# First attention of a two-layer macaron kernel: sixteen two-head steps become twelve four-head steps, and two weight splits move into the projections

**Trace summary.** One profiled execution on the slowest core, in us unless ns is written; L12 is line 12 of the kernel. 1 busy time (PEld: TensorE's weight loads), 2 busy tenths in 40 slices (PEclk: granted clock), 3 DMA queues, 4 the chain that ended last, 5 costly groups with the idle time before them and its releaser, 6 DMA issues. The chain is left out here.

```text
span 1104.2 us, 21104 instructions
## 1 busy us (share of the span) xinstructions
PE 990.7 (90%) x7858; PEld 671.4 (61%) x7896; DVE 751.4 (68%) x1865; ACT 585.7 (53%) x1167; POOL 399.0 (36%) x261
## 2 busy tenths in 40 slices
PE   5999679899889998889989879999999999999697
PEld 3787413333333333478867657777787777777586
DVE  7757977687878775154468747776767767777644
ACT  6442406566666666544256445555656555566264
POOL 3102210315522531000025216655556556566254
PEclk9999759899999989989989999999999999999898
DMA  4011434414541401022010000000000000000001
GB/s 106 4 77 40 146 55 84 88 44 71 97 75 49 88 26 69 1 77 74 3 38 1 1 1 2 2 1 1 2 1 2 1 2 1 1 1 2 1 1 39
DMA packets 25184, 37.95 MB, mean 34 GB/s; under 512 B 3001, under 2 KB 20905, under 8 KB 23561
## 3 DMA queue, kind: packets, MB, share of 16 engines
q1 hardware_dynamic: 25080, 36.59, 14.1%
HBM read 30.53 MB, written 5.85 MB: 33 GB/s over the span
## 5 line engine op out<-in xcount | busy, mean ns | idle before, releaser
L798 POOL TENSOR_SCALAR P<-P,rec 128x1024 f32<-128x1024 f32 (+7 forms) x128 | 220.2, 1726 | 175.5 <-DVE rec L1847 175.5
L922 ACT ACTIVATE PT<-bank 128x512 f32<-128x512 f32 (+2 forms) x320 | 159.8, 554 | 88.1 <-PE bank L1270 65.8
L1707 DVE CUSTOM_DVE_ANT_0 bank<-bank,stripS 128x128 f32<-128x128 f32 (+1 forms) x224 | 130.0, 606 | 33.7 <-PE bank L1212 32.4
L1433 PE MATMUL pair<-KH,QH 128*128 128x512 f16 (+3 forms) x576 | 115.8, 328 | 16.6 <-ACT P L988 13.8
L988 ACT ACTIVATE P<-pair,nm 128x1024 f32<-128x1024 f32 (+7 forms) x128 | 95.6, 747 | 56.1 <-DVE nm L1826 56.0
L1474 PE MATMUL bank<-PT,VH 128*128 128x128 f16 x1728 | 117.2, 219 | 0.1
L1212 PE MATMUL bank<-KT,QT 96*128 96x128 bf16 (+1 forms) x336 | 104.5, 341 | 11.2 <-DVE MX L1707 8.8
L1474 PEld LDWEIGHTS bank<-PT,VH 128*128 128x128 f16 x1728 | 107.0, 98 | 2.9 <-DVE PT L1855 0.2
L1855 DVE TENSOR_TENSOR PT<-bank,PT 128x384 f16<-128x384 f32 (+1 forms) x192 | 99.8, 548 | 11.7 <-ACT PT L806 11.7
L1254 PE MATMUL bank<-QT,KT 128*128 128x512 bf16 (+3 forms) x346 | 93.2, 326 | 15.4 <-ACT PT L922 10.7
L1822 DVE TENSOR_REDUCE mx<-pair 128x1 f32<-128x1024 f32 (+7 forms) x128 | 95.8, 748 | 10.7 <-PE pair L1435 10.7
(11 more groups left out here) (181 smaller groups left out, 1960.6 us busy)
## 6 DMA issues: line engine op xcount, KB each, us to landing
KT<-qk_dram SPq DMA_DIRECT2D x21, 192.0 KB
stripS<-band_rows SPq DMA_DIRECT2D x28, 128.0 KB, 2.1
qk_dram<-parts SPq DMA_DIRECT2D x12, 256.0 KB, 2.1
stripT<-seq_dram SPq DMA_DIRECT2D x27, 88.0 KB, 8.9
q_raw<-w_gu SPq DMA_DIRECT2D x4, 512.0 KB, 10.8
w_raw<-w_dense SPq DMA_DIRECT2D x2, 1024.0 KB, 7.0
w_raw<-w_q SPq DMA_DIRECT2D x2, 1024.0 KB, 4.8
QT<-qk_dram SPq DMA_DIRECT2D x14, 128.0 KB
```

Source lines behind the costliest of these rows:

```text
L798: pool.tensor_scalar(rows, rows, rec1[:, m % 4:m % 4 + 1], None, ALU.mult).then_inc(s["pn"], 1)
L922: act.activation(PT[:, jb % 2, h0 + hs[0]:h0 + hs[-1] + 1, o:o + ni], src, ACT.Exp).then_inc(s["s2_exp"], 1)
L1433: ins = pe.matmul(out, QH1[:, h % 2, l, P * ib:P * (ib + 1)], KH1[:, r, h // (H1 // GR), HALF * c:HALF * c + nj], start=(i == 0), stop=(i ...
L1707: dve.tensor_tensor_reduce(out, out, stripS[:, h, HALF - nj:HALF], 1.0, LOWEST, ALU.add, ALU.max, mx).then_inc(s["s1_max"], 1)
```

**Timings so far.**

| | before |
|---|---|
| time, median of 3 | 1098.7 us (1098.09 to 1098.98) |
| profiled execution: own time, span | 1106.05 us, 1104.2 us |
| PE busy | 990.7 us, 90% of the span |
| PE weight loads busy | 671.4 us, 61% |
| DVE busy | 751.4 us, 68% |
| ACT busy | 585.7 us, 53% |
| POOL busy | 399.0 us, 36% |
| mean granted TensorE clock | 0.957 of full speed |

**Computes.**

```python
def _L0_attn_ref(hidden_states, Wq, Wk, Wv, Wo, learnable_bias, softmax_offset):
    ...
    scores = jnp.einsum('bhid,bhjd->bhij', q, k) * scale
    in_band = causal & (diag < MAX_BIAS_LENGTH)
    bias = jnp.where(in_band, learnable_bias[:, jnp.clip(diag, 0, MAX_BIAS_LENGTH - 1)], 0.0)
    scores = scores + bias[None]
    scores = jnp.where(causal[None, None], scores, -jnp.inf)
    off = softmax_offset[None, :, None]
    m = jnp.maximum(jnp.max(scores, axis=-1), off)
    p = jnp.exp(scores - m[..., None])
    denom = jnp.sum(p, axis=-1) + jnp.exp(off - m)
    out = jnp.einsum('bhij,bhjd->bhid', p, v) / denom[..., None]
    ...
x = x + 0.5 * _L0_ffn_ref(_layernorm(x), ...)
x = x + _L0_attn_ref(_layernorm(x), ...)
x = x + 0.5 * _L0_ffn_ref(_layernorm(x), ...)
x = x + 0.5 * _L1_ffn_ref(_layernorm(x), ...)
x = x + _L1_attn_ref(_layernorm(x), w_q, w_kv, w_dense)
x = x + 0.5 * _L1_ffn_ref(_layernorm(x), ...)
```

**Modification.** The second look of a group now goes in 12 units: the first half of the queries with key blocks 0 to 3, then the second half with key blocks 0 to 7, all four heads together. It has four banks for its scores (2, 3, 4, 6) where it had three, and one accumulator (bank 7), used by the two halves in turn, where it had two. `PT` holds four units instead of two key blocks, at the same size. In a unit PE issues the four (or two) score tiles with first looks between them, then all bands of the unit, then one first look, then the values of the unit before, then what is left of the first looks. The lead of the first look over the second grows from 12 to 16 tiles (4 to 12 for the first group), and the transpositions of maxima and outputs move to other places. Of the second attention's weights the keys' and values' piece is now the third of five; the two query pieces are split beside steps 8 and 10 of the projections, which wait for them at step 14.

```diff
-        PT = z("PT", [P, 2, GH, S], F32)
+        PT = z("PT", [P, 4, GH, HALF], F32)
...
-            out = []
-            for b, i0, ni in reversed(tiles2(jb)):
-                out += [(b, i0, ni, (0, 1))] if 2 * ni <= HALF else [(b, i0, ni, (0,)), (b, i0, ni, (1,))]
-            return out
-        first2 = [sum(2 * len(score_tiles(j)) for j in range(jb)) for jb in range(TB + 1)]
-        N2 = first2[TB]
-        LEAD, LEAD_FIRST = 12, 4
-        PER_STEP = [[4, 4, 4, 4, 4, 4, 4, 4, 3, 3, 3, 3, 3, 3, 3, 3]]
-        PER_STEP += [[2, 2, 3, 3, 3, 3, 3, 3, 3, 3, 3, 3, 3, 3, 4, 4]] * (NG - 1)
-        assert sum(PER_STEP[0]) == GH * N1 + LEAD - LEAD_FIRST and sum(PER_STEP[1]) == GH * N1
+        UNITS2 = [(half, jb) for half in range(2) for jb in range(4 * half + 4)]
+        NU = len(UNITS2)
+        def unit_columns(u):
+            half, jb = UNITS2[u]
+            i0 = max(HALF * half, P * jb)
+            return i0, HALF * (half + 1) - i0
+        def score_tiles(u):
+            i0, ni = unit_columns(u)
+            return [(0, 1), (2, 3)] if 2 * ni <= HALF else [(0,), (1,), (2,), (3,)]
+        first2 = [sum(len(score_tiles(v)) for v in range(u)) for u in range(NU + 1)]
+        N2 = first2[NU]
+        LEAD, LEAD_FIRST = 16, 12
+        PER_UNIT = [[5, 4, 3, 3, 5, 5, 5, 5, 5, 5, 4, 3]]
+        PER_UNIT += [[5, 4, 3, 2, 5, 5, 5, 5, 5, 4, 3, 2]] * (NG - 1)
...
-        TURNS = {2: ("o", -1, 0), 3: ("o", -1, 1), 7: ("m", 1, 0), 13: ("m", 1, 1)}
-        def turn(g, st):
-            kind, d, h = TURNS.get(st, (None, -NG, 0))
+        TURNS = {1: ("o", -1, 1), 3: ("m", 1, 0), 5: ("o", 0, 0), 8: ("m", 1, 1)}
...
+        SCORE_BANKS = (2, 3, 4, 6)
+        def score_bank(i2):
+            return bank[SCORE_BANKS[i2 % 4]]
+        ACC = 7
...
-            if c < 4:
-                return WQ1[:, part, c - 2, :]
-            return WKV1[:, part, :, :].rearrange("p k n -> p (k n)")
+            if c == 2:
+                return WKV1[:, part, :, :].rearrange("p k n -> p (k n)")
+            return WQ1[:, part, c - 3, :]
+        QUERY_WEIGHTS_AT = {8: 3, 10: 4}
...
+                        n = NU * g + u
+                        i0, ni = unit_columns(u)
+                        if n >= 4:
+                            act.wait_ge(s["pv"], n - 3)
+                        for k, hs in enumerate(score_tiles(u)):
+                            i2 = at_s2(g, u, k)
                             act.wait_ge(s["s2"], i2 + 1)
-                            if TB * g + jb >= 2:
-                                act.wait_ge(s["pv"], TB * g + jb - 1)
-                            o = i0 - jb * P
-                            src = bank[2 + i2 % 3][:, 0:len(hs) * ni].rearrange("p (h n) -> p h n", h=len(hs))
-                            act.activation(PT[:, jb % 2, h0 + hs[0]:h0 + hs[-1] + 1, o:o + ni], src, ACT.Exp).then_inc(s["s2_exp"], 1)
-                        if st == 0 and g:
-                            outputs(g - 1)
-                        use = turn(g, st)
+                            src = score_bank(i2)[:, 0:len(hs) * ni].rearrange("p (h n) -> p h n", h=len(hs))
+                            act.activation(PT[:, n % 4, hs[0]:hs[-1] + 1, 0:ni], src, ACT.Exp).then_inc(s["s2_exp"], 1)
+                            if k == 1 and UNITS2[u][1] == 0 and n:
+                                output_copy(n)
...
+            def output_copy(n):
+                g, half = (n - 1) // NU, UNITS2[(n - 1) % NU][0]
+                act.wait_ge(s["pv"], n)
                 if g:
-                    act.wait_ge(s["otr"], 2 * g)
-                for b in range(2):
-                    copy(oS[:, HALF * b:HALF * (b + 1)], bank[6 + b]).then_inc(s["acc_ev"], 1)
+                    act.wait_ge(s["otr"], 2 * (g - 1) + half + 1)
+                copy(oS[:, HALF * half:HALF * (half + 1)], bank[ACC]).then_inc(s["acc_ev"], 1)
...
+                    if t in QUERY_WEIGHTS_AT:
+                        layer1_weights(QUERY_WEIGHTS_AT[t])
...
-                if t in (1, 4, 7):
-                    layer1_weights(2 + t // 3)
+                if t == 4:
+                    layer1_weights(2)
...
+            def look2(g, u, k):
+                i0, ni = unit_columns(u)
+                i2 = at_s2(g, u, k)
+                if u == 0 and k == 0:
+                    for half in range(2):
+                        pe.wait_ge(m_in[half], 32 * (g + 1))
+                if i2 >= 4:
+                    pe.wait_ge(s["s2_exp"], i2 - 3)
                 else:
                     pe.wait_ge(s["s1_max"], GH * N1)
-                for j, h in enumerate(hs):
-                    ins = pe.matmul(bank[2 + i2 % 3][:, ni * j:ni * (j + 1)], KT3[:, g % 3, h0 + h, P * jb:P * (jb + 1)],
-                                    queries(g)[:, h0 + h, i0:i0 + ni], start=(j == 0), stop=True, skip_group_check=True)
-                if band_of(i0, ni, jb)[0] <= 0:
+                    pe.wait_ge(s["m_ev"], 1)
+                jb = UNITS2[u][1]
+                for j, h in enumerate(score_tiles(u)[k]):
+                    ins = pe.matmul(score_bank(i2)[:, ni * j:ni * (j + 1)], KT3[:, g % 3, h, P * jb:P * (jb + 1)],
+                                    queries(g)[:, h, i0:i0 + ni], start=(j == 0), stop=True, skip_group_check=True)
+                if band_of(u)[0] <= 0:
...
+            def look2_bands(g, u):
+                if u == 0:
                     pe.wait_ge(strip_t[g % 2], 48 * (g // 2 + 1))
-                b, i0, ni, hs = score_tiles(jb)[k]
-                n, at = band_of(i0, ni, jb)
+                i0, ni = unit_columns(u)
+                n, at = band_of(u)
                 if n > 0:
-                    for j, h in enumerate(hs):
-                        for q in range(4):
-                            rows = slice(STRIP_ROWS * q, STRIP_ROWS * (q + 1))
-                            first = STRIP_ROWS * (3 - q) + at
-                            ins = pe.matmul(bank[2 + at_s2(g, jb, h0, k) % 3][rows, ni * j:ni * j + n], flipb[:, :],
-                                            stripT[:, g % 2, h0 + h, first:first + n], start=False, stop=True, skip_group_check=True)
-                    ins.then_inc(s["s2"], 1)
-            def values(g, jb, half):
-                b, i0, ni = [t for t in tiles2(jb) if t[0] == half][0]
-                pe.wait_ge(s["s2_exp"], N2 * g + first2[jb + 1])
+                    for k, hs in enumerate(score_tiles(u)):
+                        for j, h in enumerate(hs):
+                            for q in range(4):
+                                rows = slice(STRIP_ROWS * q, STRIP_ROWS * (q + 1))
+                                first = STRIP_ROWS * (3 - q) + at
+                                ins = pe.matmul(score_bank(at_s2(g, u, k))[rows, ni * j:ni * j + n], flipb[:, :],
+                                                stripT[:, g % 2, h, first:first + n], start=False, stop=True, skip_group_check=True)
+                        ins.then_inc(s["s2"], 1)
+            def values(n):
+                if n < 0:
+                    return
+                g, u = n // NU, n % NU
+                half, jb = UNITS2[u]
+                i0, ni = unit_columns(u)
+                pe.wait_ge(s["s2_exp"], N2 * g + first2[u + 1])
+                if u == 0:
+                    pe.wait_ge(s["vst"], g + 1)
                 if jb == 0:
-                    pe.wait_ge(s["vst"], g + 1)
-                    if g:
-                        pe.wait_ge(s["acc_ev"], 2 * g)
+                    if n:
+                        pe.wait_ge(s["acc_ev"], 2 * g + half)
                     else:
                         pe.wait_ge(s["m_ev"], 2)
                 for h in range(GH):
-                    o = i0 - jb * P
-                    ins = pe.matmul(bank[6 + b][32 * h:32 * (h + 1), i0 - HALF * b:i0 - HALF * b + ni], V32[:, g % 2, jb, h, :],
-                                    PT[:, jb % 2, h, o:o + ni], start=(jb == 0), stop=True, skip_group_check=True)
-                if half == 1:
-                    ins.then_inc(s["pv"], 1)
-            def values_at(g, st):
-                jb = st // 2 - 1
-                if jb < 0:
-                    g, jb = g - 1, TB - 1
-                halves = [t[0] for t in tiles2(jb)]
-                if g >= 0 and (len(halves) == 2 or st % 2 == 0):
-                    values(g, jb, halves[st % 2])
+                    ins = pe.matmul(bank[ACC][32 * h:32 * (h + 1), i0 - HALF * half:i0 - HALF * half + ni], V32[:, g % 2, jb, h, :],
+                                    PT[:, n % 4, h, 0:ni], start=(jb == 0), stop=True, skip_group_check=True)
+                ins.then_inc(s["pv"], 1)
...
-                    for st in range(2 * TB):
-                        jb, h = st // 2, 2 * (st % 2)
-                        ahead = look1_at(g, st)
-                        n = len(score_tiles(jb))
-                        for k in range(n):
-                            look2(g, jb, h, k)
+                    for u in range(NU):
```

(134 more changed lines are left out.)

**Predicted.** PE was taken to set the pace in the first attention, its idle time there the most that can be won. Minus 9 (idle) plus 6 (turns) minus 3 plus 2 (weights) gave minus 4 us: 1094.5 us, range 1081 to 1109.

**Outcome.** The edit hardly moved the run time (-0.23%).

The changed kernel took 1096.1 us (median of 20 runs, 1093.47 to 1098.64), the kernel before in the same 20 rounds 1098.39 us: a ratio of 0.9977, 95% interval 0.9966 to 0.9988. It is faster by 2.3 us, in the forecast direction and range, with about half the forecast size (4.2 us).

The account below looks back on a forecast made before the run.

Parts of the forecast that it names:

- The weights: Feed-forward and projections: moving two query splits saves about 3 us; step 14 of the projections may wait 2 us.
- PE's idle time in the attention: First attention: fourth score bank, longer lead and later transposition win half of PE's some 19 us idle, minus 9 us.
- The turns: First attention: 42 changes between full and 32-column products a group, not 32, at 0.1 us each; plus 6 us.
- The feared other side: First attention: exponentials wait for a unit's bands, 0.3 us lost in each of nine units; near 1110 us; slower 0.35.

**Why the prediction was right, and what made up its size.**

**Main cause of the outcome.** The 2.3 us came with the move of the two query-weight pieces, not with the attention: the move alone, on the attention of before, took 1096.96 us against 1098.68 (ratio 0.9979, interval 0.9963 to 0.9996), the new attention alone 1099.13 us (ratio 1.0001, interval 0.9981 to 1.0021). In the traces the attention's loop took 296.3 us with the new attention alone and 296.1 with the move alone. The new attention won waits and gave them back, in turns of PE between full (128-column) and 32-column products and in a new wait at its start.

Of the forecast 4 us the attention was to bring 3 (9 won, 6 lost) and the weights 1 (3 won, 2 lost). The weights did as forecast, or better; the attention brought nothing that the runs show. That the time came out on the forecast side is due to the smaller term, and in that it was luck.

**PE's idle time in the attention.** The forecast was that PE sets the pace and that half of its idle time, 9 us, can be won by a fourth score bank and a longer lead. The direction was right, the size too high: in a steady group of four heads at the full clock PE's idle time fell from 3.4 to 2.4 us, and in the whole loop from 28.5 (299.8 less 271.3 busy) to 25.0 us (296.0 less 271.0). With the 3.9 us of the new wait at the start set aside, and the 0.9 us that stood there before, the loop won 28.5 - 0.9 - 25.0 + 3.9 = 6.5 us. The loop was taken as 240 us with 19 us idle; it is 300 us long with 28.5, so that the share won is a quarter and not a half. Which of the fourth bank, the longer lead and the moved transpositions won it was not separated.

**The turns.** The forecast counted 32 turns a group before and 42 after, ten more in each of eight groups, and took 0.1 us for one, less what hides in waits, plus 6 us in all. The price held. With the first look (the scores that give the row maxima) between bands and values taken out of the changed kernel, 24 turns were left in a steady group, the kernel took 1088.07 us (ratio 0.9895 to the kernel before) and four groups 140.9 instead of 148.6 us: 0.11 us a turn. With such a look put into the kernel before, it took 1107.09 us against 1099.16, and four groups 156.9 instead of 151.8 us: 0.07 us a turn. The cost stands for the most part in PE's busy time, not in its waits. The count did not hold: the weight loads of all eight groups have 256 turns before and 306 after, 50 more and not 80, since the last group has no first looks left (24 turns against 32) and the seventh has as many as before. At 0.07 to 0.11 us that is 3.5 to 5.5 us. Read directly it is less: in a steady group at the full clock PE is busy 34.3 us before and 34.7 after, 0.04 us for each of ten more turns; what offset the rest was not separated.

**The weights.** The forecast was 3 us won in the feed-forward and 2 us lost at step 14 of the projections. At the same granted clock the feed-forward became 2.7 us shorter (55.6 to 52.9 us) and the stretch to the second attention 1.6 us longer (35.8 to 37.4), with PE idle 1.2 us before the first query product. So the mechanism and its sizes held, net 1.1 us; the timed gain of the move alone is 2.3 us by the ratio (0.4 to 4.1), which holds this 1.1, and what makes up the other 1.2 us, if anything does, is not shown.

**What the forecast left out: the start.** It had no term for the first unit. A unit of four heads needs the maxima of all four, and their transposition was issued behind twelve first looks, so that copy and transfer ran while PE stood idle 3.91 us; the kernel before began with two heads and waited 0.91 us. The stretch from the first of these looks to the end of the first group is 10.5 + 37.8 = 48.3 us after, and 2.9 + 38.1 = 41.0 us with the attention of before: 7.3 us lost. From there to the last values it took 247.4 us after, at a granted clock of 1.00, and 255.1 with the attention of before, at 0.99: 7.7 us won. The clock at the start went with the loss. PE was busy 5.9 of the 10.5 us ahead of the first group, and the granted clock stood at its lower level (0.50, 1.2 GHz) until about 177 us of the span, well inside the first group; with the attention of before PE was busy 2.2 of the 2.9 us, and the clock rose at about 169 us. Either side of the rise, first with the attention of before, then in the changed kernel (stretch and its length; busy us of PE, weight loads, DVE, ACT and POOL; granted clock; DMA share and GB/s):

```profile
163.60:168.60 5.00, 4.00 (x17) 1.84 (x19) 3.37 (x15) 1.95 (x4) 0.00 (x0) 0.50 0.00 0
168.80:204.60 35.80, 33.04 (x344) 12.61 (x345) 29.10 (x100) 22.56 (x44) 0.00 (x0) 1.00 0.40 73
```

```profile
161.40:176.70 15.30, 10.27 (x46) 3.84 (x48) 8.94 (x35) 2.98 (x6) 0.00 (x0) 0.50 0.30 52
176.90:209.70 32.80, 31.28 (x323) 12.42 (x324) 26.87 (x92) 21.42 (x44) 0.00 (x0) 1.00 0.29 54
```

Fewer leading looks did not help (1098.0 us, with the same 3.91 us idle). The transposition issued behind four of the twelve did: idle time 0.38 us, the stretch to the end of the first group 4.8 us shorter, the kernel 1090.28 us instead of 1096.1. The rest of these 5.8 us lies in other stages, where the granted clock differed. This is the step that failed: the sum was drawn from the steady groups alone, where the change is 0.6 us a group shorter (37.7 to 37.1 us), and the start took that back.

**The feared other side**, that ACT and PE take turns because all exponentials of a unit wait for its bands, did not come: PE's waits for ACT's banks fell from 9.3 to 6.3 us in like stretches.

**What to carry to other kernels.**

Where small-column products alternate with full ones, count the turns and keep the small ones together: they cost here 0.07 to 0.11 us each and hide for the most part in the busy time, so that a table of waits shows little of them. When units of work become wider, follow the first unit by itself: everything that it needs must be ready at once, and the transfer with the longest chain behind it is to be issued first, with filling work behind it and not ahead. Test the parts of a joint change alone, since the part with the large diff may be the one that nets zero. The two repairs found here, the look behind the values and the earlier transposition, were not run together.

**What the runs showed of the hardware.**

- The cost of a turn between 128-column and 32-column products was for the most part busy time of PE: with 18 turns a group less, PE was busy 131.9 us instead of 138.9 us in four groups of the same products.
- The granted clock weighed as much as the change. Over 41 timed executions of the kernel before the mean granted clock lay between 0.958 and 0.972 and the time between 1106.3 and 1094.5 us, about 0.7 us for each 0.001 by a straight line through them; a feed-forward with the same split of work took 52.9 us at 0.94 and 49.8 at 1.00. The trace of the kernel before, with three groups of the attention at 0.95 to 0.96, took 299.5 us for the loop where the same attention took 296.1 in another trace with the weights moved. Stages of two traces are therefore to be compared at like clocks.
- The granted clock rose later where PE waited at the start: it stood at 0.50 to about 177 us of the span with the wait of 3.91 us ahead of the first unit, and to about 171 us with a wait of 0.38 us and the same leading looks.
- A 128 x 2048 subtraction on DVE took 3385 ns beside POOL's work and 2288 ns where POOL stood idle.
